# An attention block on eight cores: the order of the input loads, of the first query block, and of the loads of each head group is changed

### What is the reference?

```python
def layer(X, Wq, Wk, Wv, Wo, W, b, A, B, gate_w, gate_b, c, wmod):   # X: 2 x 2048 x 1024
    mod = (silu(c) @ wmod).reshape(2, 6, 1, -1)
    sa, ca, ga, sb, cb, gb = (mod[:, i] for i in range(6))
    ga = (2 * (ga >= 0) - 1) * maximum(abs(ga), 0.25)                # gb in the same way
    h = layernorm(X) * (1 + ca) + sa
    Q = rope((h @ Wq).reshape(2, 2048, 32, 32))                      # 32 query heads of 32
    K = rope((h @ Wk).reshape(2, 2048, 8, 32))                       # 8 key and value heads
    V = (h @ Wv).reshape(2, 2048, 8, 32)
    attn = softmax(where(causal, Q @ K.T / sqrt(32), -inf))          # 4 query heads share a key head
    X = X + ga * ((attn @ V) @ Wo)
    h = layernorm(X) * (1 + cb) + sb
    ffn = h @ W.T + b + lora(h, A, B, rank chosen by softmax(h @ gate_w.T + gate_b))
    return X + gb * ffn
```

### What does the change do?

The load of the first modulation rows is issued ahead of those of wk and wv. The low part of wv is computed by VectorE and no longer by GpSimd. The first query block is projected inside chunk 3, behind its first value block, and rotated and split ahead of the rest. The four pieces of wq share two staging buffers. The load of one group's queries is three transfers with the four heads in one access pattern, where it was twelve. The first shift row is issued behind the store of query block 5. And the loads of the queries and keys of group g+2 stand ahead of the late weight rows of group g in SP's queue.

```diff
+def chunk_units(n):
+
+    values = [("v", n, a) for a in range(TT)]
+    return [("k", n, m) for m in range(KVB)] + values[:1] + ([("q", CHUNKS, 0)] if n == CHUNKS - 1 else []) + values[1:]
+
+
+UNITS = [unit for n in range(CHUNKS) for unit in chunk_units(n)] + [("q", CHUNKS, m) for m in range(1, QB)]
+NUNIT = len(UNITS)
+NROT = CHUNKS * KVB + QB
+V_BANKS = (2, 3, 6, 7)
...
-        stage_q = [at(a, f"stage_q{i}", [P, KB, M_PER_PIECE * P]) for i, a in enumerate((56, 64, 48, 72))]
+        stage_q = [at(a, f"stage_q{i}", [P, KB, M_PER_PIECE * P]) for i, a in enumerate((56, 64, 56, 64))]
...
-        HEADS_DMA, PARTS_DMA = 3 * G, 3
+        HEADS_DMA, PARTS_DMA = 3, 3
...
                     if p == 0:
 
                         sp.wait_ge(tp_done, LAST_TURN[2] + 1)
-                    if p == 2:
-                        sp.wait_ge(tp_done, LAST_TURN[3] + 1)
+                    if p >= 2:
+                        sp.wait_ge(wq_lo, M_PER_PIECE * (p - 1))
                     src = rows(io["wq"])[:, :, p * M_PER_PIECE * P:(p + 1) * M_PER_PIECE * P]
                     sp.dma_start(stage_q[p][:, :, :], src).then_inc(wq_in[p], 16)
...
                 def load_q(g, landed):
                     for row, part in ((0, 0), (1, 0), (2, 1)):
-                        for h in range(G):
-                            head = (g * G + h) * D
-                            sp.dma_start(f32(qst[g % NST][row * D:(row + 1) * D, :, h * QU:(h + 1) * QU]),
-                                         QS[part, head:head + D, :].rearrange("d (u r) -> d u r", r=QU)).then_inc(landed, 16)
+                        sp.dma_start(f32(qst[g % NST][row * D:(row + 1) * D, :, :].rearrange("d u (h r) -> d u h r", h=G)),
+                                     QS[part, g * P:(g + 1) * P, :].rearrange("(h d) (u r) -> d u h r", h=G, r=QU)).then_inc(landed, 16)
...
                     load_x(0, half)
+                load_lead(0)
                 sp.dma_start(wk_raw[:, :, :], rows(io["wk"])).then_inc(wk_in, 16)
                 sp.dma_start(wv_raw[:, :, :], rows(io["wv"])).then_inc(wv_in, 16)
-                load_lead(0)
                 load_lead(1)
...
                     if n == 2:
                         load_wq(0)
                         load_wq(1)
-                    if n == 3:
-                        load_wq(2)
-                        load_wq(3)
-                    for _, i, m in rot_units(n):
-                        store(n, i, m)
+                    (_, i0, m0), (_, i1, m1) = rot_units(n)
+                    store(n, i0, m0)
                     load_rope(n + 1)
+                    store(n, i1, m1)
                 is_stored(CHUNKS * KVB - 2)
                 is_stored(CHUNKS * KVB - 1)
-
-                sp.wait_ge(wlo_done, 1 + M_PER_PIECE)
+                sp.wait_ge(tp_done, len(TURNS))
                 load_k(0, slice(0, T), first_k)
+                load_wq(2)
+                load_wq(3)
                 for _, i, m in rot_units(CHUNKS):
                     store(CHUNKS, i, m)
                     if m == 0:
                         is_stored(i)
-
-                        sp.wait_ge(wlo_done, 1 + 2 * M_PER_PIECE)
                         load_q(0, first_q)
...
                         load_q(m - 1, loaded[(m - 1) % NST])
+                    if m == SHIFT_FIRST:
+                        shift_rows(0)
 
                 for g in range(HKV):
-                    shift_rows(g)
-                    if g == 0:
+                    if g:
+                        shift_rows(g)
+                    else:
                         for i in (NROT - 2, NROT - 1):
...
+                    if g and g + NST - 1 < HKV:
+
+                        sp.wait_ge(scores_ready, g * NS)
+                        load_q(g + NST - 1, loaded[(g + NST - 1) % NST])
+                        load_k(g + NST - 1, slice(0, T), loaded[(g + NST - 1) % NST])
                     for j in range(sum(LATE_IN[:g]), sum(LATE_IN[:g + 1])):
...
-                    if g and g + NST - 1 < HKV:
-
-                        sp.wait_ge(scores_ready, g * NS)
-                        load_q(g + NST - 1, loaded[(g + NST - 1) % NST])
-                        load_k(g + NST - 1, slice(0, T), loaded[(g + NST - 1) % NST])
...
-                weight_low(WQ_SPLIT + QB // 2)
-                weight_low(WQ_SPLIT + QB // 2 + 1)
-                for _, i, m in rot_units(CHUNKS):
+                pool.wait_ge(tp_done, len(TURNS))
+                ones_rows(0)
+                for _, i, m in rot_units(CHUNKS)[1:]:
+                    if m in (1, 2):
+                        weight_low(WQ_SPLIT + QB // 2 + 2 * m - 2)
+                        weight_low(WQ_SPLIT + QB // 2 + 2 * m - 1)
                     low_rot(i)
...
                         v_part(n, u, a, 0, KB)
+                        if n == CHUNKS - 1 and a == 0:
+                            rot_part(CHUNKS, rot_units(CHUNKS)[0][0], 0, 0, KB)
```

More of the change, by code:

```diff
@@ L85 @@
 TURN_LATE = 3
+def chunk_units(n):
[5 more added lines that the diff above has]
+V_BANKS = (2, 3, 6, 7)
 def first_unit(n):
-    return n * (KVB + TT)
+    return UNITS.index(("k", n, 0) if n < CHUNKS else ("q", n, 1))
 def rot_units(n):
-    if n == CHUNKS:
-        return [(first_unit(CHUNKS) + m, CHUNKS * KVB + m, m) for m in range(QB)]
-    return [(first_unit(n) + m, n * KVB + m, m) for m in range(KVB)]
+    kind, blocks = ("q", QB) if n == CHUNKS else ("k", KVB)
+    return [(UNITS.index((kind, n, m)), n * KVB + m, m) for m in range(blocks)]
 def v_units(n):
-    return [(first_unit(n) + KVB + a, n * TT + a, a) for a in range(TT)]
-NROT = CHUNKS * KVB + QB
-NUNIT = first_unit(CHUNKS) + QB
+    return [(UNITS.index(("v", n, a)), n * TT + a, a) for a in range(TT)]
 UNIT_OF = {u: ("rot", i) for n in range(CHUNKS + 1) for u, i, _ in rot_units(n)}
 UNIT_OF.update({u: ("v", i) for n in range(CHUNKS) for u, i, _ in v_units(n)})
-ACC_BANKS = (0, 1, 2, 3, 6, 7)
 def bank_of(u):
-    return (u - first_unit(CHUNKS)) % 4 if u >= first_unit(CHUNKS) else ACC_BANKS[u % len(ACC_BANKS)]
+    kind, _, m = UNITS[u]
+    return V_BANKS[m] if kind == "v" else m % 4
 def unit_before(u):
-    if u >= first_unit(CHUNKS) + 4:
-        return u - 4
-    return u - len(ACC_BANKS)
+    return next((b for b in range(u)[::-1] if bank_of(b) == bank_of(u)), None)
 UNITS_PER_STEP = CH // P
@@ L179 @@
 EARLY_TAIL = 7
+SHIFT_FIRST = 5
 EARLY_PIECES = [(m, k) for m in range(EARLY_FROM, QB) for k in range(0, KB, Q_PIECE)]
@@ L378, in program @@
         wk_lo = sem("wk_lo")
+        wv_lo = sem("wv_lo")
         wlo_done = sem("wlo_done")
@@ L738, in _ @@
                 root(0)
-                weight_low(WV_SPLIT)
                 for n, k in TURNS[:LAST_TURN[1] + 1]:
@@ L754, in _ @@
                         low_rot(i1)
+                        low_rot(NROT - QB)
                     else:
@@ L770, in ones_rows @@
                     pool.wait_ge(ones_done, j + 1)
-                weight_low(WQ_SPLIT + QB // 2)
-                weight_low(WQ_SPLIT + QB // 2 + 1)
-                for _, i, m in rot_units(CHUNKS):
-                    low_rot(i)
[L776 to L781, removed]
+                pool.wait_ge(tp_done, len(TURNS))
[4 more added lines that the diff above has]
+                        weight_low(WQ_SPLIT + QB // 2 + 2 * m - 1)
+                    low_rot(i)
                     if m == 1:
@@ L846, in modulate @@
                         act.wait_ge(wk_lo, 1)
-                        act.wait_ge(wlo_done, 1)
+                        act.wait_ge(wv_lo, 1)
                     act.wait_ge(tp_done, i + 1)
@@ L903, in _ @@
                     if n == CHUNKS - 1:
-                        for m in range(QB // 2):
-                            weight_high(WQ_SPLIT + m)
+                        weight_high(WQ_SPLIT)
+                        weight_high(WQ_SPLIT + 1)
                     v0, v1, v2, v3 = [unit[:2] for unit in v_units(n)]
@@ L909, in _ @@
                         high_rot(i0)
+                        high_rot(i1)
+                        weight_high(WQ_SPLIT + 2)
+                        weight_high(WQ_SPLIT + 3)
                         copy_v(*v1)
-                        high_rot(i1)
+                        high_rot(NROT - QB)
                         copy_v(*v2)
@@ L1096, in weight_low @@
                     dve.wait_ge(whi_done, i + 1)
-                    nc.vector.tensor_tensor(lo, src, f32(hi), ALU.subtract).then_inc(wk_lo if i == WK_SPLIT else wq_lo, 1)
+                    nc.vector.tensor_tensor(lo, src, f32(hi), ALU.subtract).then_inc((wk_lo, wv_lo)[i] if i < WQ_SPLIT else wq_lo, 1)
                 def rotate(n, u, i):
-                    if u == first_unit(n):
+                    if UNITS[u][2] == 0:
                         dve.wait_ge(rope_in, 16 * (n + 1))
@@ L1119, in _ @@
                 norm(0)
+                modulation(0)
                 weight_low(WK_SPLIT)
-                modulation(0)
+                weight_low(WV_SPLIT)
                 modulation(1)
@@ L1140, in _ @@
```

(17 more changed lines are left out.)

### Where does the old version spend its time?

How to read it: one execution, slowest core, us unless ns; L and a number is a source line. 1 busy time by engine, 2 the same in 40 slices (tenths; PEclk the granted TensorE clock), 3 DMA queues, 4 the chain that set the end, 5 groups by cost and what they waited for, 6 DMA issues and landing times.

```text
span 804.0 us, 9935 instructions; the slowest of 8 cores (786.4 to 804.0 us)
## 1 busy us (share of the span) xinstructions
PE 651.0 (81%) x3884; PEld 409.7 (51%) x3884; DVE 482.6 (60%) x766; ACT 278.7 (35%) x513; POOL 295.3 (37%) x164
## 2 busy tenths in 40 slices
PE   2378999949968995685796698698699859997997
PEld 2367988936643542332342343353344325676876
DVE  5895851448748886386386258239369345356633
ACT  2246337300023453253243143234354423334220
POOL 1466448470113535145135124315435325361000
PEclk9989999979978998698688567657797879998999
DMA  8993256347241214214114203302500152460001
GB/s 250 337 270 144 86 151 183 114 112 172 75 151 59 81 45 118 48 51 115 47 53 104 54 1 109 77 1 79 105 2 27 2 126 99 133 217 30 27 27 53
DMA packets 83171, 79.07 MB, mean 98 GB/s; under 512 B 58354, under 2 KB 64882, under 8 KB 82356
## 3 DMA queue, kind: packets, MB, share of 16 engines
q1 hardware_dynamic: 83124, 78.44, 34.4%
HBM read 67.79 MB, written 10.50 MB: 97 GB/s over the span
## 4 chain that ended last, share of the span: by engine, by line
PE 57%; DVE 17%; DMA 11%; SPq 7%; POOL 4%; ACT 2%; issue 2%; DVEq 0%; ACTq 0%; POOLq 0%
PE ps L1484 10%; PE ps L1458 9%; PE ps L1498 8%; PE ps L1425 8%; PE ps L1644 7%; SPq L556 5%; DVE stage_l L1054 5%; PE ps L1441 4%; PE ps L1509 4%; DVE maxp L1168 4%; DMA kst<-k_scratch 3%; DMA stage_g<-in_wT 2%; DMA stage_g<-in_wo 2%; DMA stage<-in_wmodT 2%; DVE rden L1201 2%; PE ps L1532 2%
## 5 line engine op out<-in xcount | busy, mean ns | idle before, releaser
L1168 DVE TENSOR_REDUCE maxp<-ps 128x1 f32<-128x512 f32 (+2 forms) x320 | 181.7, 601 | 153.9 <-PE ps L1462 93.7
L986 ACT ACTIVATE probs<-ps 128x512 f32<-128x512 f32 (+1 forms) x320 | 165.0, 534 | 288.7 <-PE ps L1484 167.6
L812 POOL TENSOR_TENSOR probs<-probs,probs 128x1920 f32<-128x1920 f32 (+3 forms) x64 | 151.6, 2370 | 264.8 <-ACT probs L986 171.3
L1458 PE MATMUL ps<-kst,qst 96*128 96x512 f32 (+2 forms) x320 | 146.0, 474 | 85.1 <-DMA kst<-k_scratch 56.4
L1484 PE MATMUL ps<-qst,kst 98*128 98x512 f32 (+1 forms) x320 | 154.8, 490 | 12.8 <-DMA qst<-shift_row 8.8
L1458 PEld LDWEIGHTS ps<-kst,qst 96*128 96x128 f32 x320 | 75.2, 237 | 98.2 <-issue 57.0
L1484 PEld LDWEIGHTS ps<-qst,kst 98*128 98x128 f32 x320 | 70.8, 222 | 101.7 <-issue 55.2
L1498 PE MATMUL ps<-probs,v 128*32 128x512 f32 (+15 forms) x1024 | 99.7, 467 | 0.0
L1054 DVE CUSTOM_DVE_ANT_0 stage_l<-stage_l,silu_late 128x1024 f32<-128x1024 f32 x32 | 77.4, 2417 | 0.0
L713 POOL TENSOR_TENSOR hT<-hf,hT 128x512 fp32r<-128x512 f32 x32 | 48.1, 1512 | 36.5 <-ACT hT L858 36.2
L1532 PE MATMUL ps<-wo,ot 128*128 128x512 f32 x192 | 48.0, 406 | 9.2 <-DVE wo L1219 9.2
(11 more groups left out here) (124 smaller groups left out, 666.8 us busy)
## 6 DMA issues: line engine op xcount, KB each, us to landing
stage_l<-in_wmodT SPq DMA_DIRECT2D x32, 512.0 KB, 3.3
stage<-in_wmodT SPq DMA_DIRECT2D x8, 1024.0 KB, 21.0
kst<-k_scratch SPq DMA_DIRECT2D x24, 256.0 KB, 4.6
qst<-q_scratch SPq DMA_DIRECT2D x96, 64.0 KB, 2.9
xa<-in_x SPq DMA_DIRECT2D x4, 1024.0 KB, 7.7
k_scratch<-qhl SPq DMA_DIRECT2D x8, 512.0 KB, 3.1
stage_q<-in_wq SPq DMA_DIRECT2D x4, 1024.0 KB, 8.2
q_scratch<-qhl SPq DMA_DIRECT2D x8, 512.0 KB, 3.0
```

The source lines that it names most:

```text
L812: nc.gpsimd.tensor_tensor(both, both, probs[second % PB][:, 2 * j + 1:NT, :, :], ALU.add).then_inc(pair_added, 1)
L986: nc.scalar.activation(probs[tile % PB][:, u0:u1, :, :].rearrange("p u h r -> p (u h r)"), s_exp[:, n % 2, 0:(u1 - u0) * P], ACT.Exp, scal ...
L1168: nc.vector.tensor_reduce(maxp[:, g % 2, u, t0 // ROUND_TILES:t0 // ROUND_TILES + 1], s_max[:, r % RING_BUFS, 0:(t1 - t0) * P], AX.X, ALU. ...
L1458: ins = nc.tensor.matmul(s_max[:, r % RING_BUFS, 0:(t1 - t0) * P], qst[i][0:3 * D, u, :], kst[i][0:3 * D, t0 * P:t1 * P], start=True, stop ...
```

### What were the times without the change?

| what | value |
|---|---|
| median of 3 runs | 813.89 us (812.08 to 819.18) |
| the profiled execution's own time | 805.8 us |
| span of its slowest core | 804.0 us |
| TensorE matmul busy | 651.0 us, 81% |
| VectorE busy | 482.6 us, 60% |
| ScalarE, GpSimd busy | 278.7 and 295.3 us |
| packets under 512 B | 58354 of 83171 |
| chain that ended last | PE 57%, DVE 17%, DMA 11%, SPq 7%, POOL 4% |
| transfers in that chain | SPq L556 5%, DMA kst<-k_scratch 3% |

### Faster or slower?

Faster: a run takes 12.1% less time than it did.

The kernel after took 715.3 us (713.83 to 718.11), the one before 812.99 us beside it (810.84 to 819.18): a ratio of 0.8792, with a 95% interval of 0.8736 to 0.8847. Some executions of a kernel are some per cent slower, with a lower granted clock on the cores of one die (855.27 us for the kernel before, at 0.74 to 0.76 on the cores 0 to 3 and 0.85 to 0.90 on the others), and every ratio in this document compares only the other executions, so that it can differ from the quotient of two medians. The profiled execution of the kernel after took 714.8 us, and its slowest core, core 6, had a span of 712.9 us.

The account below looks back on a forecast made before the run. It took the order of transfers in SP's queue to hold the kernel up from 234.6 us to the last scores. Gains of 78 (scores), 6 (first queries) and 6 (shift row) made 90: 813.9 - 90 = 724 us, range 698 to 758.

Parts of the forecast that it names:

- What held the kernel up: SP's queue: loads of group g+2 stand behind late weight rows of group g; TensorE waits for kst five times, 56.4 us.
- The twelve issues: SP's queue: twelve query issues of a group become three; with the new order all five waits should go, no separate size.
- The clock: Scores: the waits also cost granted clock, 0.60 in the first wait, 0.50 for 19.7 us after a later one; 22 us.
- the 56 of the waits: Scores: TensorE's five waits for kst, 56.4 us in all, should go; 56 of the 78 us gained.
- cycles of 45 to 46 us: Seven groups between first and last shift row: 45 to 46 us each without holes, where they took 56.7.
- 78 predicted for the scores: First to last shift row: seven groups at 45.5 us, 318.5 us where they took 396.8, a gain of 78.
- The front: Ahead of the groups: first queries and first shift row wait less, 6 us each, 12 gained.
- The wait for the first queries: Front: this 10.2 us wait mostly goes, the new order of query weights gives a part back; gain 6 us.
- The wait for the first shift row: Front: the row no longer stands behind the stores of blocks 6 and 7; 6 of 8.8 us gained.
- The start of the kernel, put at 0: First modulation rows ahead of wk and wv help VectorE a little, wv's low part takes that back: 0.
- After the last group: Behind the last group's scores nothing changes, no gain.
- The way to the other side: All groups: pauseless TensorE granted only 0.60, 61 busy us for 40 steps, about 835 us; slower by over 1%: 0.02.

### Why the prediction of 724 us was right, and where its terms were off

The prediction was 724 us, with 698 to 758 as range; 715.3 were measured. TensorE works through eight head groups one after the other, and a cycle is the time from one group's shift row (the softmax's shift, which the scores of the group wait for) to the next. The five cycles between groups 1 and 6 are the ones in which the kernel before waited for keys (`kst`).

**What held the kernel up, and the main cause.** The prediction said that the loads of queries and keys for group g+2 stood in SP's queue behind weight rows that VectorE frees only at step 28 of group g, while TensorE wants the queries and keys at step 32. That is shown, and it is the main cause of the gain. With nothing changed in the old kernel but the place of these loads in the queue, the time fell to 0.8939 of the kernel before (0.8862 to 0.9015), of the whole change's 0.8792. TensorE's five waits for `kst`, 61.2 us in the mean of the cores, were gone on every core, and the five cycles took 221.5 us (mean of the four cores that began their scores as before) where they had taken 301.3, the same as after the whole change (221.1).

**The twelve issues.** The prediction named the twelve short issues beside the order, as one reason why the waits should go, and gave them no price. They were a small part. With three transfers for twelve in the old order, the waits still took 54.3 us of 61.2, and the kernel 0.9899 of its time (0.9804 to 0.9995); a transfer of four heads took 1.6 us to issue where one head took 0.61. With twelve put back into the new kernel it took 721.3 us where it takes 715.3. In the profiled executions 3.0 us of that loss lay ahead of the scores and 3.9 in the scores, where in the last group TensorE's waits for the last shift row and for the weights of the output product read 20.0 us and not 16.0 (mean of the cores; why they were longer isn't shown). Nothing of it lay between the groups: the five cycles took 220.9 us against 221.1.

**The clock.** The prediction added 22 us to the 56 of the waits, since the granted clock had fallen to 0.50 in and behind them; it looked for cycles of 45 to 46 us. The measured cycles are 44.2 us (221.1 / 5), and their gain of 80.2 us is 61.2 of waits and 19.0 of clock. Over all seven cycles, from the first shift row to the last, the mean is 45.4 us, as forecast, but only because the first, in whose course the last query blocks are still rotated (up to 220 us on the slowest core), took 53.9. That the 19 us are clock was shown apart from the loads: with the old, late loads, and TensorE busy through each of the waits with 66 matmuls that nobody reads (15.26 us), the clock was 1.00 in the 20 us behind all of these fills on all cores, and the cycles less the filling work and what was left of the waits (0.6 us) took 220.8 us where the cycles less the waits had taken 240.1. The kernel itself gained little by it, 0.9951 of its time (0.9907 to 0.9994), as the filling work took 76.3 us where the waits had taken 61.2. The Trainium skill, page "TensorE: Matmul & The Clock Gate", section "HAM oscillation — how this bites in real kernels", describes this pattern, a wait for a transfer behind which the next matmuls run at the lower clock. The trace agrees: in the third wait of the kernel before the clock fell to 0.50, and it was 0.50 in the next 24 us of matmuls.

**Sizes.** The 56 us for the waits were read on one core, the slowest, which had the least of them (56.4; the others had 57.9 to 63.7). The clock's part was put at 22 and came to 19. So the waits came out 5.2 larger and the clock 3 smaller than told, and by luck the two misses nearly cancel: 78 predicted for the scores, 80.3 measured.

**The front.** 12 us were predicted and 12.4 measured (scores begin at 223.0 where they began at 235.3), but not in the parts as told. The wait for the first queries fell by 4.7 us in the mean of the cores (10.9 to 6.2), not 6: the query block was stored early, behind the load of the keys and two pieces of `wq`, but on the slowest core the store was issued at 153.1 us and the loads from 162.5 to 166.8, while TensorE was ready at 165.3 and went on at 170.3. The wait for the first shift row fell by 7.8, not 6: it went altogether. The last shift row, of which the prediction says nothing, came late instead on three cores (8.2 to 12.2 us). The start of the kernel, put at 0, gained 0.8 us (first rotation at 69.4 where it was at 70.2). These three make 13.3, so 0.9 us was lost elsewhere, and no run shows where. With only these parts of the change the kernel took 0.9851 of its time (0.9784 to 0.9918), about 12 us.

**After the last group** nothing was predicted, and nothing came: 111.1 us from the last score to the end in both. The largest waits that are left among the scores lie just ahead of that, in the last group: for the weights of the output product and the last shift row TensorE waited 16.0 us in the mean of the cores, and 13.6 before, so the change did nothing for it.

**The way to the other side** was a clock held at 0.60 by work without pauses. It didn't come: over the scores the granted clock was 0.88, above the 0.79 of before.

The sum of the terms was 90 us. In the profiled executions the mean core became 92.7 us shorter (12.4 ahead of the scores, 80.3 in them, 0 behind them), and between the medians it was 97.7. The profiled executions took 805.8 and 714.8 us, so the one of the kernel before was 7 us below its median, which no term stands for: the sum missed the medians by 7.7 us.

### What carries over to other kernels?

In a queue that issues in order, a load is as late as the slowest wait ahead of it: look in the waits of the issuing queue for what stands in front of a late load, and put first what is free first. A wait of TensorE costs more than itself, here 61 us of waits took 19 us of clock with them, so by an estimate from these two numbers a hole of 10 us in such a kernel is to be priced at about 13. Cutting the number of issues helps where they lie on the path (the first queries), and does nothing where the order already hides them.

### What did the runs show of the hardware that had not been expected?

A short rest of a wait is enough to lose most of the clock. In the kernel before, 44 matmuls that nobody reads filled 10.27 us of each of the five waits for keys. Where 4.1 to 6.4 us stayed idle behind them (24 times on the eight cores), the clock in the next 20 us was 0.50 to 0.84; where at most 1.8 us stayed idle (16 times), it was 0.91 to 1.00. The cycles gave back only 5.5 of the 19 us (240.1 to 234.6, in an execution of 816.3 us where the median is 808.9). In the kernel before the clock came back after very different times of full work: about 9 us behind the first wait (0.86 in the window from 335 to 339 us, 1.00 in the next), about 27 us behind the third.

It also fell where TensorE had waited for no transfer. Windows of the kernel after, core 6 (busy us of each engine with the number of its instructions, granted clock, busy share of the DMA engines, GB/s):

```profile
core 6: us, PE busy (x) PEld busy (x) DVE busy (x) ACT busy (x) POOL busy (x), PEclk, DMA share, GB/s
325.00:330.00 5.00, 3.85 (x23) 1.08 (x21) 5.00 (x8) 1.94 (x4) 2.17 (x2) 0.97 0.32 105
330.00:335.00 5.00, 5.00 (x21) 2.14 (x17) 5.00 (x7) 1.30 (x3) 2.12 (x1) 0.50 0.13 33
335.00:340.00 5.00, 5.00 (x19) 2.19 (x18) 4.28 (x9) 2.18 (x4) 0.18 (x1) 0.51 0.43 152
340.00:345.00 5.00, 5.00 (x40) 2.47 (x39) 4.86 (x7) 2.67 (x6) 5.00 (x2) 1.00 0.08 29
...
545.00:569.00 24.00, 5.17 (x13) 3.99 (x13) 7.79 (x10) 0.00 (x0) 0.00 (x0) 0.51 0.79 91
```

Ahead of the fall TensorE was busy for 3.85 of 5 us: VectorE was busy throughout, and TensorE waited for its reductions in pieces of at most 0.6 us. Ten us at 0.50 followed. Such falls, of 3 to 10 us, come in nearly every group on all cores, with the 66 filling matmuls too. On core 6 they make 65 us at 0.50. The last window shown is another case: in it TensorE waited 20.8 us for the weights of the output product, and the clock was low for 24 us. The two together, 89 us at half the clock in 379, are what is missing between the 0.88 of the scores and full clock; no run here took either away.

And one transfer with four times the data and one more dimension took 1.6 us to issue in the median (1.5 in the kernel after), up to 7.7 us, where a small one took 0.61: in this kernel the length of an issue grew with the transfer, so fewer issues saved a third of the queue's time (7.3 to 4.9 us a group, by the medians) and not three quarters.
